# Macaron layer on eight cores: first products from the unscaled input, constants made on chip

### What does this kernel compute?

```python
# x: (8, 512, 128), float32; _layernorm has no affine part
def _global_net(h, ...):    # gelu, gelu, sigmoid: 128 -> 64 -> 32 -> 1
def _coupling_net(h, ...):  # gelu x3, sigmoid:    128 -> 128 -> 64 -> 32 -> 1
def _twist(x):
    o_r, o_i, p_r, p_i = jnp.split(x, 4, axis=-1)
    return jnp.concatenate([p_r, -p_i, -o_r, o_i], axis=-1)

def _L0_ffn_ref(x, ...):
    gf = _global_net(x.mean(axis=1, keepdims=True), ...)
    out = x
    for _ in range(3):
        tf = _coupling_net(out, ...)
        coupling = 0.1 + adaptive_range * (0.7 * gf + 0.3 * tf - 0.5) * 2.0
        out = out + coupling * _twist(out)
    return out

x = x + 0.5 * _L0_ffn_ref(_layernorm(x), ...)
x = x + attention(_layernorm(x), w_qkv, w_out)   # 16 heads of 8, rotary, softmax
x = x + 0.5 * _L0_ffn_ref(_layernorm(x), ...)
```

### What was edited?

The first matmuls of both feed-forwards and the q, k and v projections take x without its factor 1/sqrt(var + eps). In the first feed-forward ScalarE subtracts x from its mean (so the sign is negative); later the mean is taken out by weights multiplied on chip with I - 1/128. The factor is applied to z and u by VectorE, to the rotary tables for q and k, and to v in its copy. u stays in PSUM. The first layer of the first cycle is a transpose of z, as in later cycles. The token mean is a matmul with rstd. Identity and signs are made by GpSimd; the first small transfer shrinks from 392 to 264 columns, the second from 738 to 227. GpSimd's memset of vst moves behind its first twist, and the twists of out2 behind both halves' out2. Fillers have other counts and places.

```diff
-WARM = (9, 2, 1), 9, (2, 3, 2, 11), 6
-START_WARM = 3, 4
-CYCLE_WARM = 6, 3, 2, 3, 7
+WARM = 8, (1, 4, 1), (2, 3, 2), 6
+EARLY_WARM, FIRST_WARM, START_WARM = (1, 1), (2, 5, 2, 7), (6, 2, 5, 9, 4, 7)
+CYCLE_WARM = 8, 3, 2, 3, 7
...
 # GpSimd
+            nc.gpsimd.affine_select(ident[:], ident[:], [[-1, P]], ALU.not_equal, 1.0, base=0, channel_multiplier=1)\
+                .then_inc(s("ident_made"), 1)
...
                 for a in range(2):
-                    twist(tx, xn, a, "tx_done", w("sign"))
+                    twist(tx, xn, a, "tx_done", sign[:])
+                if n == 0:
+                    attention_constants()
...
                 for a in range(2):
                     state(n, 1, a, out2, tw1, out1, "out2_done")
+                for a in range(2):
                     pool.wait_ge(s(f"out2_done{a}"), n + 1)
-                    twist(tw2, out2, a, "tw2_done", w("half_sign"))
-
-            attention_constants()
+                    twist(tw2, out2, a, "tw2_done", half_sign[:])
...
 # VectorE, in feed_forward(n); scaled() multiplies by rstd (and by -1 where n == 0)
+            def take_z(n, a):
+                dve.wait_ge(s(f"ln_rstd{a}"), 2 * n + 1)
+                    scaled(n, z[0][:, HALF_T * a + k], first_layer(a)[:, k, 0], HALF_T * a + k).then_inc(s(f"z_done{a}"), 1)
+            def take_u(n, a):
+                    last = scaled(n, first_layer(a)[:, k, 1], first_layer(a)[:, k, 1], HALF_T * a + k)
...
+                if n == 0:
+                    normalise(0, 0, xs[0])
                 take_z(n, 0)
+                if n == 0:
+                    take_mean(n)
+                take_z(n, 1)
+                if n:
+                    take_mean(n)
+                if n:
+                    normalise(2, 0, xs[2])
+                normalise(2 * n, 1, xs[2 * n])
+                take_u(n, 0)
                 dve.wait_ge(s("gth_done"), n + 1)
...
                 next_z(n, 0, 0)
-                take_z(n, 1)
+                take_u(n, 1)
                 coupling(n, 0, 1)
...
-            for a in range(2):
-                normalise(1, a, xs[1])
+            def scale_tables(a):
+                dve.wait_ge(s(f"ln_rstd{a}"), 2)
...
+                nc.vector.tensor_tensor(by_tile(token_cos[:]), by_tile(lg("cos")), rows, ALU.mult)
+                nc.vector.tensor_tensor(by_tile(token_sin[:]), by_tile(lg("sin")), rows, ALU.mult).then_inc(s("tables_ready"), 1)
...
-            residual(0)
-            dve.wait_ge(s("y2_done"), 1)
-            token_stats(2, 0, xs[2])
-            aggregate(2, 0)
-            variance(2, 0)
-            residual(1)
...
-            for a in range(2):
-                normalise(2, a, xs[2])
+            for a in range(2):
+                residual(a)
+            for a in range(2):
+                dve.wait_ge(s("y2_done"), a + 1)
+                moments(2, a, xs[2])
             feed_forward(1)
...
 # ScalarE
+            def subtract_mean(a, k):
+                nc.scalar.activation(xc[:, t], xs[0][:, t], ACT.Identity, bias=mv[:, t, 0:1], scale=-1.0).then_inc(s(f"xc_done{a}"), 1)
...
+            act.wait_ge(s("cw_ready"), 1)
+            copy(centered[:], ps[:, GLOBAL, CENTERED_COL:CENTERED_COL + 2 * D + 64]).then_inc(s("cw_done"), 1)
             for a in range(2):
                 take_xT(1, a)
...
-            copy(vst[:, :, :, 0:DH].rearrange("p t h d -> p (t h) d"),
-                 ps[:, V_BANK, :].rearrange("p (n d) -> p n d", d=DH)).then_inc(s("v_done"), 1)
+            for t in range(T):
+                last = nc.scalar.activation(vst[:, t, :, 0:DH], ps[:, V_BANK, P * t:P * t + P].rearrange("p (h d) -> p h d", d=DH),
+                                            ACT.Copy, scale=rstd[:, t:t + 1])
+            last.then_inc(s("v_done"), 1)
...
 # TensorE
+                one = nc.tensor.transpose(ps[:, CHAIN[a], P * k:P * k + P], (xc, xs[1], xs[2])[call][:, t], ident[:])
...
+            def fourth_cycle():
+                keep_warm(START_WARM[0], P)
+                transpose_half(2, 0)
+                keep_warm(START_WARM[1], P)
+                transpose_half(2, 1)
+                keep_warm(START_WARM[2], P)
+                product_z(1, 0)
+                product_z(1, 1)
+                keep_warm(START_WARM[3], P)
+                turn_half(1, 0, 0)
+                mean(1)
+                product_u(1, 0, 0)
+                turn_half(1, 0, 1)
+                layer2(CYCLES, 0)
+                global1(1)
...
+                keep_warm(START_WARM[5], P)
```

More of the change, by code:

```diff
@@ L140, in macaron_kernel @@
         xT = sb("xT", [P, 2, HS])
-        z = [None] + [sb(f"z{i}", [P, T, D]) for i in (1, 2)]
-        us, zb = sb("us", [P, T, D]), sb("zb", [P, T, D])
+        xc = sb("xc", [P, T, D])
+        z = [sb(f"z{i}", [P, T, D]) for i in range(3)]
         h1, h2, h3 = sb("h1", [P, 2, HS]), sb("h2", [P, 2, P]), sb("h3", [65, 2, P])
         cc = sb("cc", [P, 3, 2, 2])
-        gm, gh1, gh2, gth = sb("gm", [P, 2]), sb("gh1", [64, 1]), sb("gh2", [32, 1]), sb("gth", [P, 1])
+        gm, gh1, gh2, gth = sb("gm", [P, 1]), sb("gh1", [64, 1]), sb("gh2", [32, 1]), sb("gth", [P, 1])
         s0 = sb("s0", [P, HALF_T])
@@ L278, in _ @@
             nc.gpsimd.memset(warm[:].bitcast(F32), 0.0).then_inc(s("warm_ready"), 1)
+            nc.gpsimd.memset(ident[:], 0.0).then_inc(s("zero_ready"), 1)
+            pool.wait_ge(s("zero_ready"), 1)
+            nc.gpsimd.affine_select(ident[:], ident[:], [[-1, P]], ALU.not_equal, 1.0, base=0, channel_multiplier=1)\
+                .then_inc(s("ident_made"), 1)
+            for table, size in ((sign, 1.0), (half_sign, 0.5)):
+                nc.gpsimd.memset(table[:], size).then_inc(s("sign_ready"), 1)
+            pool.wait_ge(s("sign_ready"), 2)
+            for table, size in ((sign, 1.0), (half_sign, 0.5)):
+                nc.gpsimd.memset(table[:, 32:96], -size).then_inc(s("sign_ready"), 1)
             def invert(call, a):
@@ L399, in first_layer, with scaled, take_mean @@
                 return ps[:, ZU[a]:ZU[a] + HALF_T, 0:2 * D].rearrange("p t (e d) -> p t e d", e=2)
-            def sum_tokens(n, a):
-                dve.wait_ge(s(f"xT_done{a}"), 2 * n + 1)
-                nc.vector.tensor_reduce(gm[:, a:a + 1], xT[:, a], AX_X, ALU.add).then_inc(s(f"gm_done{a}"), 1)
+            def scaled(n, dst, src, t):
+                if n == 0:
+                    return nc.vector.tensor_scalar(dst, src, rstd[:, t:t + 1], -1.0, ALU.mult, ALU.mult)
+                return nc.vector.tensor_scalar(dst, src, rstd[:, t:t + 1], None, ALU.mult)
             def take_z(n, a):
+                dve.wait_ge(s(f"ln_rstd{a}"), 2 * n + 1)
                 for k in range(HALF_T):
[L408 to L414, removed]
+                    dve.wait_ge(s(f"z_ready{a}"), HALF_T * n + k + 1)
+                    scaled(n, z[0][:, HALF_T * a + k], first_layer(a)[:, k, 0], HALF_T * a + k).then_inc(s(f"z_done{a}"), 1)
+            def take_u(n, a):
+                for k in range(HALF_T):
+                    dve.wait_ge(s(f"u_ready{a}"), HALF_T * n + k + 1)
+                    last = scaled(n, first_layer(a)[:, k, 1], first_layer(a)[:, k, 1], HALF_T * a + k)
+                last.then_inc(s(f"us_done{a}"), 1)
+            def take_mean(n):
+                dve.wait_ge(s("gm_ready"), n + 1)
+                nc.vector.tensor_copy(gm[:], ps[:, GLOBAL, MEAN_COL:MEAN_COL + 1]).then_inc(s("gm_done"), 1)
             def coupling(n, c, a):
@@ L511, in _ @@
             feed_forward(0)
+            def scale_tables(a):
+                dve.wait_ge(s(f"ln_rstd{a}"), 2)
+                by_tile = lambda v: v.rearrange("p (n t c) -> p n t c", n=2, t=T)[:, :, tiles(a)]
+                rows = rstd[:, tiles(a)].unsqueeze(1).unsqueeze(3).to_broadcast([P, 2, HALF_T, 4 * DH // 2])
+                nc.vector.tensor_tensor(by_tile(token_cos[:]), by_tile(lg("cos")), rows, ALU.mult)
+                nc.vector.tensor_tensor(by_tile(token_sin[:]), by_tile(lg("sin")), rows, ALU.mult).then_inc(s("tables_ready"), 1)
+            dve.wait_ge(s("large_in"), 16)
             for a in range(2):
-                normalise(1, a, xs[1])
-            dve.wait_ge(s("large_in"), 16)
+                scale_tables(a)
+            dve.wait_ge(s("tables_ready"), 2)
             dve.wait_ge(s("qk_ready0"), 1)
@@ L632, in feed_forward @@
                 first = CYCLES * n
-                for a in range(2):
-                    take_xT(2 * n, a)
                 if n == 0:
+                    subtract_mean(0, 0)
+                    subtract_mean(0, 1)
+                    subtract_mean(1, 0)
+                    take_xT(0, 0)
+                    subtract_mean(1, 1)
+                    take_xT(0, 1)
                     act.wait_ge(s("weights_ready"), 2)
                     act.wait_ge(s("small_in"), 16)
-                for a in range(2):
-                    gelu1(first, a)
-                global1(n)
+                    act.wait_ge(s("rest_in"), 16)
+                else:
```

(179 more changed lines are left out.)

96 lines of the change are left out of this document (44 added, 52 removed).

### Where does the old version spend its time?

How to read it: one execution, slowest core, us unless ns; L and a number is a source line. 1 busy time by engine, 2 the same in 40 slices (tenths; PEclk the granted TensorE clock), 3 DMA queues, 4 the chain that set the end, 5 groups by cost and what they waited for, 6 DMA issues and landing times.

```text
span 112.4 us, 2059 instructions; the slowest of 8 cores (111.7 to 112.4 us)
## 1 busy us (share of the span) xinstructions
PE 99.8 (89%) x747; PEld 48.8 (43%) x751; DVE 76.5 (68%) x184; ACT 71.6 (64%) x158; POOL 45.4 (40%) x92
## 2 busy tenths in 40 slices
PE   5959999976979598899899999999999999999980
PEld 2335766634823333333224332213434735576650
DVE  4672497295649979998999889794503395179652
ACT  4126464752184289999999998989977504645550
POOL 8361299933059999940101010100000037049980
PEclk9999999999999999999999999999999999999997
DMA  2942000000000000000000000000000000000002
GB/s 79 134 113 114 0 0 6 3 0 0 0 0 6 6 0 0 0 0 0 0 0 6 0 0 0 6 0 0 0 0 6 0 0 0 0 0 9 0 0 93
DMA packets 1018, 1.63 MB, mean 14 GB/s; under 512 B 112, under 2 KB 752, under 8 KB 1008
## 3 DMA queue, kind: packets, MB, share of 16 engines
q1 hardware_dynamic: 720, 0.99, 3.3%
q10 hardware_dynamic: 288, 0.51, 2.1%
HBM read 1.23 MB, written 0.26 MB: 13 GB/s over the span
## 4 chain that ended last, share of the span: by engine, by line
PE 38%; POOL 20%; ACT 15%; DVE 14%; DMA 5%; issue 4%; SPq 0%; DVEq 0%; POOLq 0%
PE ps L936 12%; ACT probs L708 9%; PE ps L920 6%; POOL out L302 5%; DMA smalls<-small 5%; POOL tw L291 5%; POOL out L299 4%; DVE nmax L534 4%; PE ps L898 3%; ACT qkst L591 3%; PE ps L871 3%; PE ps L754 2%; DVE x L454 2%; PE ps L741 2%; PE ps L731 2%
## 5 line engine op out<-in xcount | busy, mean ns | idle before, releaser
L534 DVE TENSOR_REDUCE nmax<-ps 128x2 f32<-128x1024 f32 x32 | 37.5, 1218 | 4.0 <-PE ps L898 4.0
L708 ACT ACTIVATE probs<-ps 128x512 f32<-128x512 f32 x64 | 33.6, 612 | 3.0 <-PE ps L920 2.8
L731 PE MATMUL ps<-warm 128*128 128x128 bf16 (+1 forms) x147 | 25.4, 298 | 1.3 <-POOL warm L278 1.1
L920 PE MATMUL ps<-qmst,qkst 64*128 64x512 bf16 x64 | 17.5, 381 | 0.7 <-ACT qmst L591 0.2
L936 PE MATMUL ps<-probs,vst 128*32 128x512 f32 (+1 forms) x160 | 16.9, 516 | 0.2
L731 PEld LDWEIGHTS ps<-warm 128*128 128x128 bf16 x151 | 12.7, 106 | 9.5 <-issue 4.2
L898 PE MATMUL ps<-qkst 64*128 64x512 bf16 x64 | 13.3, 382 | 1.0 <-DVE qkst L525 0.6
L283 POOL TENSOR_TENSOR rstd<-var,minus_half 128x2 f32<-128x2 f32 x6 | 4.2, 706 | 23.9 <-DVE var L383 23.8
L920 PEld LDWEIGHTS ps<-qmst,qkst 64*128 64x128 bf16 x64 | 4.9, 93 | 13.9 <-ACT probs L708 10.3
L871 PE MATMUL ps<-ident_bf,tok 128*128 128x128 bf16 x96 | 8.1, 220 | 2.4 <-POOL tok L255 1.5
L591 ACT ACTIVATE xT<-ps 128x256 f32<-128x256 f32 x6 | 2.2, 383 | 11.8 <-PE ps L736 11.8
(11 more groups left out here) (102 smaller groups left out, 153.9 us busy)
## 6 DMA issues: line engine op xcount, KB each, us to landing
larges<-large SPq DMA_DIRECT2D x1, 384.0 KB, 3.0
smalls<-small ACTq DMA_DIRECT2D x1, 369.0 KB, 6.1
out<-x SPq DMA_DIRECT2D x2, 128.0 KB, 1.8
smalls<-small SPq DMA_DIRECT2D x1, 196.0 KB, 5.8
x<-x ACTq DMA_DIRECT2D x1, 128.0 KB, 3.2
x<-x SPq DMA_DIRECT2D x1, 128.0 KB, 3.0
```

What stands on the lines that cost most here:

```text
L534: nc.vector.tensor_reduce(nmax[:, p, lt], ps[:, bank:bank + 2, :], AX_X, ALU.max, negate=True).then_inc(s("s_used"), 1)
L708: nc.scalar.activation(probs[:, of % SLOTS, S * at:S * at + S], ps[:, bank, :], ACT.Exp, scale=SCALE)\
L731: nc.tensor.matmul(ps[:, bank, 0:columns], warm[:, 0:P], warm[:, 0:columns], start=True, stop=True)
L920: last = nc.tensor.matmul(ps[:, bank, :], qkst[rows, p, 1, P * at:P * at + P], qmst[rows, p, :], start=True, stop=True)
```

### What were the times without the change?

| what | value |
|---|---|
| time, median of 3 runs | 114.23 us (114.05 to 114.89) |
| profiled execution | 114.19 us, span of its slowest core 112.4 us |
| spans of the eight cores | 111.7 to 112.4 us |
| granted TensorE clock | 0.992 to 1.000 of full speed |
| PE busy | 99.8 us (89%) |
| DVE busy | 76.5 us (68%) |
| ACT busy | 71.6 us (64%) |
| POOL busy | 45.4 us (40%) |
| chain that ended last | PE 38%, POOL 20%, ACT 15%, DVE 14%, DMA 5%, issue 4% |

### What did the forecast say?

The prediction took latency chains across engines to bound the touched stages, though TensorE is busy most of the span. Gains 0.6 + 0.8 + 1.4 + 2.4 + 0.6 = 5.8 us, less 0.6, gave 5.2: 109.0 us, range 107.2 to 111.4.

### What happened to the run time?

New time over old: 0.9766, so faster.

The changed kernel takes 111.65 us, median of 4 runs (111.57 to 111.70), against 114.25 us (114.05 to 114.89): a ratio of 0.9766, 95% interval 0.9735 to 0.9796, so 2.6 us less.

What follows compares the result with a forecast made beforehand.

Steps and rivals of the forecast that it cites:

- Three terms of the forecast's sum: First feed-forward's first coupling 0.6 us earlier; out2 of both halves before any twist, 0.8 us there and 0.6 us at the end.
- First coupling 0.6 us earlier: First feed-forward: on-chip identity, centred-x transposes and a shorter transfer bring its first coupling, at 13.18 us before, 0.6 us earlier.
- GpSimd's new order worth 0.8 us and 0.6 us: Both halves' out2 made before any twist: 0.8 us at the first feed-forward's end, 0.6 us at the second's.
- 1.4 us at attention's entry: q/k rotation, at 28.82 us before, gains 1.4 us: projection runs beside rstd, only rotary-table scaling follows; attention moves along.
- the 0.6 us taken off for the v copies and the VectorE queues: Deduction of 0.6 us from the summed gain for four scaled v copies and longer VectorE queues.
- 2.4 us to the second feed-forward's coupling: Second feed-forward: overlap with statistics puts first GELU near 93.3 us; with split products and lighter traffic, coupling 2.4 us earlier.
- The further 0.7 us that split products and lighter TensorE traffic were to bring: Second feed-forward: split z and u products and lighter TensorE traffic help bring the coupling 2.4 us earlier.
- Forecast for the slower side: Changed fillers idle TensorE, its clock falls, feed-forward float32 matmuls double in time; with late memset 115.8 us; slower: chance 0.03.

### Why was the prediction right in its direction and wrong in its size?

The forecast was 109.0 us (107.2 to 111.4), 5.2 us less than before; 111.65 us was measured, 2.6 us less, just above the range. Three terms of the forecast's sum were to save 2.0 us together and cost 1.08 us instead: the first coupling (VectorE's operation behind the tanh of a cycle), and GpSimd's new order in either feed-forward.

**Main cause of the gain: the transposes and first products no longer stand behind the statistics.** They take x itself, and rstd, the factor 1/sqrt(var + eps), is applied later. From the last rows of x to the q/k rotation it is 2.85 us instead of 4.70, and from the residual to the second feed-forward's first coupling 8.06 us instead of 9.83. With a wait put ahead of attention's transposes, so that they start only when rstd is there, the way to the rotation took 1.46 us more, and the kernel 113.76 us, or 112.81 to 113.22 us in the runs in which no core's granted clock was under 0.99. With the wait put ahead of the second feed-forward's transposes alone, residual to coupling took 2.27 us more at full clock, and the kernel 115.41 us. Added up (no run undid both), the two are worth 3.7 us at full clock, more than the 2.6 us that the change brought; by this estimate everything else in it cost about 1.1 us.

**First coupling 0.6 us earlier: wrong, it came 0.41 us later.** The prediction put the end of the xT copies (the transposed x) at about 6.3 us. The first ended at 6.42 us, started 1.43 us earlier than before, and the second at 7.78 us. It named three costs against that (a further stage for z, the scaling of u, GpSimd's memset) and left under 1 us for them; net they took 1.84 us. Between the start of the xT copy and the first GELU it is 2.59 us instead of 1.32, as z must also be scaled and transposed, with the eight token-mean products ahead of its transposes; this is read from the two traces and was not tried. From that GELU to the end of the tanh it is 0.52 us less than before, but then the scaling of u and the coupling's constant stand between tanh and coupling: 1.19 us, against 0.10 us before. GpSimd's 1.80 us memset was counted as work for GpSimd, and it also held the constant, a two-column VectorE operation, for 0.71 us instead of 0.23. With the memset at the start of the program that operation took 0.22 us, and from the first scaled z to the coupling it was 0.5 us less; the kernel took 111.36 us, which is not clear of noise. The Trainium skill, "SBUF — State Buffer", section "Who interferes with whom", says that GpSimd and VectorE share one port pair, that a copy, cast or tensor_scalar of VectorE can need it, and that whoever comes second is blocked until the other's instruction ends. The trace agrees: both held operations, the constant and in the other placement a cast (1.09 us instead of 0.16), began after the memset and ended 0.03 and 0.08 us after it.

**GpSimd's new order worth 0.8 us and 0.6 us: wrong, the stretches from first coupling to last rows of x grew by 0.23 and 0.44 us.** This step failed most: it forecast 1.4 us less for the two, and they took 0.67 us more. VectorE's waits for out2, GpSimd's state after the second cycle, did shrink, from 2.05 us to none and from 1.68 to 0.62 us. But the prediction priced the waits without the next link behind them and without the chain that then sets the end. At the end of the kernel before, the last tanh ended at 109.28 us and the coupling followed at 109.40 us, so that the wait for out2, over by 108.12 us, had set nothing there. In the first feed-forward it had: the last coupling stood 0.76 us behind the last tanh and stands 0.18 us behind it now, so 0.58 us of the 0.8 came. This is read from the traces; no run had GpSimd's old order alone put back. The chain of TensorE and ScalarE up to that tanh, however, became 0.81 us longer (10.59 us from the first coupling instead of 9.78), and in the second feed-forward 0.52 us (10.31 instead of 9.79). First to second coupling went from 4.12 to 4.81 us in the first feed-forward, 0.57 us of it by one 0.91 us product that centres the q, k and v weights ahead of a layer 4. With it cut into three products in the places of fillers, first to second coupling was 4.24 us, the last rows of x came 0.43 us sooner after the first coupling, and the kernel took 111.13 us. In the second feed-forward it went from 4.12 to 4.53 us, 0.29 us of it by 11 fillers ahead of the transposes of z. Without them that 0.29 us came back, but in five of six runs a core lost clock, and the median was 111.97 us. About 0.1 us in the second and in the third cycle is the first layer's GELU, 0.47 us instead of 0.38, since it now takes b1 as a bias every time; the Trainium skill, "ScalarE: Activation LUTs", section "What ACT_TABLE_LOAD costs", gives about 93 ns for each per-partition operand, and this row agrees.

**1.4 us at attention's entry: right in mechanism, 1.85 us measured.** Attention then moved as a whole, as forecast (60.84 and 60.85 us from rotation to residual). So the 0.6 us taken off for the v copies and the VectorE queues was not lost there: the four v copies took 1.14 us instead of 0.59 and delayed nothing.

**2.4 us to the second feed-forward's coupling: the mechanism right, 1.77 us measured.** Beyond the lead that attention passed on (1.20 us), the GELU came 1.73 us earlier, so the overlap did what was forecast. The further 0.7 us that split products and lighter TensorE traffic were to bring did not come: from that GELU to the coupling it is 4.46 us, and it was 4.50.

**Forecast for the slower side: fillers that let the clock fall.** In the changed kernel the granted clock stayed at 0.989 or more on every core. The danger is real, though: with the transposes waiting for rstd in the second feed-forward, TensorE idled for 1.84 us, and on six of the eight cores about 3.4 us at half clock, 1.2 GHz, followed, which on the slowest cost 1.64 us beside the wait itself. Two cores idled as long and kept the full clock.

### What carries over to other kernels?

A factor per row can be taken out of the operand of a matmul and put on its result: statistics then run beside transposes and products instead of ahead of them. Before a wait is priced, read what ends next behind it: where the tanh ended 0.12 us before the last coupling, a wait that was over more than a microsecond earlier was worth nothing, and where the coupling stood 0.76 us behind the tanh, it was worth at most that. And look for new small products, a moved memset or a filler inside a latency chain: three of them lengthened chains by 0.57, 0.5 and 0.29 us here, and each could be seen as one row between two links of the chain. Taking the fillers out gained nothing for the whole, since in five of six runs a core then lost clock.

### What did the runs show of the hardware that was not expected?

- A GpSimd memset of 128x2048 float32 (1.80 us) holds VectorE operations that come after its start: one of two columns for 0.71 us instead of 0.22, a cast of 128x128 for 1.09 us instead of 0.16. A scaling of u in PSUM (12.57 us, 0.36 us) ran beside the same memset without delay.
- The granted clock can fall on one core and stay full on another that did the same work. With the second u product moved forward, TensorE was busy for 1.53 of 2 us on cores 6 and 7 alike: on core 7 the clock then went to half for about 3.4 us, and the core's span was 111.2 us; core 6 kept its clock and had 109.9 us.
